# A Macaron block on one core: z of three batches read feature by token instead of turned on TensorE

## The edit

In passes 1, 2 and 3 nothing is normalised in token layout and nothing is turned. A second input holds x with features on the partitions. Mean and deviation of the 1,024 tokens are written to DRAM one value each, and read back to all 128 partitions as rows of 1,024; VectorE subtracts and multiplies them over the whole batch, and ScalarE copies the product once, as the high part, with the sum for the router. The loads of x of batches 2 and 3 and of the rope table move behind this in SyncE's queue. The ticks of all jobs are set anew; of that table only some lines are shown.

```diff
+LOADED_PASSES = (1, 2, 3)
...
-        "f_norm": {1: 189, 2: 389, 3: 809, 4: 1149, 5: 1509, 6: 1829, 7: 2166},
-        "f_route": {1: 249, 2: 509, 3: 949, 4: 1189, 5: 1549, 6: 1860, 7: 2186},
+        "f_norm": {4: 1168, 5: 1515, 6: 1889, 7: 2169},
+        "f_route": {1: 308, 2: 594, 3: 942, 4: 1182, 5: 1524, 6: 1902, 7: 2185},
...
-        "f_turn": {1: 220, 2: 426, 3: 820, 4: 1140, 5: 1506, 6: 1826, 7: 2150},
-        "f_split_w1": {1: 310},
+        "f_turn": {1: 270, 2: 522, 3: 863, 4: 1174, 5: 1506, 6: 1845, 7: 2122},
+        "f_split_w1": {1: 282},
...
-        "c_pre_out": {0: 342, 1: 349, 2: 374, 3: 385, 4: 497, 5: 503, 6: 509, 7: 565},
-        "f_load": {1: 310, 2: 601, 3: 966, 4: 1207, 5: 1572, 6: 1896, 7: 2206},
+        "c_pre_out": {0: 6, 1: 139, 2: 330, 3: 466, 4: 475, 5: 565, 6: 700, 7: 715},
+        "f_load": {1: 8, 2: 809, 3: 1396, 4: 1578, 5: 2005, 6: 2319, 7: 2344},
+        "x_load": {2: 2, 3: 5},
+        "c_rope": {0: 4},
+        "f_feat": {2: 223, 3: 1139},
+        "f_rows_out": {1: 1, 2: 7, 3: 760},
+        "f_rows_in": {1: 3, 2: 163, 3: 1261},
...
+        spread = sb("spread", [P, 2, N])
+        rows_of = nc.dram_tensor("rows_of", [B, 2, NT, P], F32, kind="Internal").ap()
...
+            def load_feat(q):
+
+                sp.wait_ge(f_turned, 1)
+                if q >= 2:
+                    sp.wait_ge(zlo_ready, q + 1)
+                sp.dma_start(f_tok[:, :, :].rearrange("p t d -> p (t d)"), x_feat[q]).then_inc(x_feat_in, 16)
+
+            def rows_out(q):
+
+                with nc.allow_non_contiguous_dma(reason="one value per token"):
+                    sp.wait_ge(f_aggr_done, NT * (q + 1))
+                    sp.dma_start(rows_of[q, 0].rearrange("t p -> p t"), f_mv[:, :, 0]).then_inc(means_out, 16)
+                    sp.wait_ge(f_rstd_done, q + 1)
+                    sp.dma_start(rows_of[q, 1].rearrange("t p -> p t"), f_rstd[:, :]).then_inc(rstds_out, 16)
+
+            def rows_in(q):
+
+                i = loaded_z(q + 1)
+                sp.wait_ge(means_out, 16 * i)
+                sp.wait_ge(rstds_out, 16 * i)
+                if i > 1:
+                    sp.wait_ge(z_scaled, i - 1)
+                sp.dma_start(spread[:, :, :], rows_of[q].rearrange("k t p -> k (t p)").unsqueeze(0).broadcast_to([P, 2, N])
+                             ).then_inc(spread_in, 16)
...
-            load_x(2)
-            load_x(3)
-            sp.dma_start(rope_sb[:, :, :], rope.rearrange("k p n -> p k n")).then_inc(rope_in, 16)
+            load_feat(1)
...
             def turn_z(q):
 
-                act.wait_ge(f_turned, q + 1)
+                f_feat = f_tok[:, :, :].rearrange("p t d -> p (t d)")
+                if q in LOADED_PASSES:
+                    act.wait_ge(z_scaled, loaded_z(q + 1))
+                    act.wait_ge(logits_up, q)
+                    if q >= 2:
+                        act.wait_ge(hid_up, SLOTS * (q - 1))
+                    nc.scalar.activation(z_hi[:, q % 2, :], f_feat, ACT.Copy, accum_out=zsum[:, 0:1]).then_inc(zhi_ready, 1)
+                    return
+                act.wait_ge(f_turned, turned_z(q + 1))
                 act.wait_ge(logits_up, q)
...
             def pre_norm(q):
-                free = take_aux(zt_ready, q, q)
-                turn(lambda t: f_tok[:, t, :], free, f_norm_done, NT * q).then_inc(f_turned, 1)
+                free = take_aux(zt_ready, turned_z(q + 1) - 1, turned_z(q + 1) - 1)
+                turn(lambda t: f_tok[:, t, :], free, f_norm_done, normed(q)).then_inc(f_turned, 1)
 
             def pre_route(q):
 
-                pe.wait_ge(zt_ready, q)
+                if q in LOADED_PASSES:
+                    pe.wait_ge(zhi_ready, q + 1)
+                else:
+                    pe.wait_ge(zt_ready, turned_z(q + 1) - 1)
...
             def pass_normalise(q):
+                if q in LOADED_PASSES:
+                    i = loaded_z(q + 1)
+                    z = f_tok[:, :, :].rearrange("p t d -> p (t d)")
+                    dve.wait_ge(x_feat_in, 16 * i)
+                    dve.wait_ge(spread_in, 16 * i)
+                    V.tensor_tensor(z, z, spread[:, 0, :], ALU.subtract).then_inc(z_centred, 1)
+                    dve.wait_ge(z_centred, i)
+                    V.tensor_tensor(z, z, spread[:, 1, :], ALU.mult).then_inc(z_scaled, 1)
+                    return
...
```

More of the change, by code:

```diff
@@ L59 @@
-        "y_turn_y": {5: 2206, 6: 2426, 7: 2600},
+        "f_norm": {4: 1168, 5: 1515, 6: 1889, 7: 2169},
+        "f_route": {1: 308, 2: 594, 3: 942, 4: 1182, 5: 1524, 6: 1902, 7: 2185},
+        "m_norm": {0: 482, 1: 897, 2: 1233, 3: 1478},
+        "m_dt": {0: 666, 1: 1039, 2: 1345, 3: 1761},
+        "m_v": {0: 702, 1: 1065, 2: 1397, 3: 1817},
+        "m_gate": {0: 911, 1: 1288, 2: 1583, 3: 1935},
+        "m_heads": {0: 973, 1: 1300, 2: 1660, 3: 2051},
+        "m_out": {0: 989, 1: 1332, 2: 1721, 3: 2053},
@@ L60 @@
+        "y_turn_y": {5: 2226, 6: 2370, 7: 4037},
     },
     "dve": {
[L62 to L76, removed]
[3 rows of a table removed]
-        "m_silu": {0: 611, 1: 998, 2: 1329, 3: 1658},
@@ L81 @@
[L81 to L95, removed]
+        "c_split_rest": {0: 1, 1: 5},
@@ new lines @@
+        "c_proj": {0: 4},
+        "c_pre_lo": {0: 6, 1: 8, 2: 9, 3: 13, 4: 16, 5: 20, 6: 52, 7: 120},
+        "c_mixer": {0: 21},
+        "f_stats": {1: 2, 2: 7, 3: 41, 4: 938, 5: 1443, 6: 1806, 7: 2391},
+        "f_normalise": {1: 10, 2: 23, 3: 677, 4: 1100, 5: 1482, 6: 1827, 7: 2440},
+        "f_scale_w2": {0: 3, 1: 18, 2: 491, 3: 1118, 4: 1493, 5: 1773, 6: 2292, 7: 2906},
+        "f_split_z": {1: 12, 2: 449, 3: 910, 4: 1293, 5: 1641, 6: 2107, 7: 2787},
+        "f_route": {1: 11, 2: 262, 3: 813, 4: 1268, 5: 1623, 6: 1909, 7: 2473},
@@ new lines @@
+        "f_split_w1": {1: 14},
+        "f_coef": {1: 15, 2: 479, 3: 1090, 4: 1486, 5: 1637, 6: 2266, 7: 2810},
+        "f_bias": {5: 1802, 6: 2737, 7: 3670},
+        "m_stats": {0: 19, 1: 640, 2: 1044, 3: 1457},
+        "m_normalise": {0: 22, 1: 694, 2: 1277, 3: 1481},
+        "m_clip": {0: 39, 1: 769, 2: 1306, 3: 1487},
[3 rows of a table added]
+        "m_silu": {0: 281, 1: 911, 2: 1325, 3: 1701},
+        "m_silu_lo": {0: 458, 1: 923, 2: 1359, 3: 1803},
+        "m_decay": {0: 530, 1: 1080, 2: 1467, 3: 1822},
+        "m_dstep": {0: 691, 1: 1243, 2: 1517, 3: 1936},
@@ new lines @@
+        "m_carry": {0: 598, 1: 1108, 2: 1480, 3: 1970},
+        "m_cos": {0: 688, 1: 1104, 2: 1477, 3: 1830},
+        "m_sin": {0: 531, 1: 1102, 2: 1532, 3: 1884},
+        "m_u": {0: 692, 1: 1219, 2: 1614, 3: 2003},
+        "m_u2": {0: 698, 1: 1265, 2: 1630, 3: 2187},
+        "m_scan": {0: 733, 1: 1300, 2: 1653, 3: 2265},
+        "m_scan2": {0: 773, 1: 1313, 2: 1668, 3: 2275},
+        "m_gated": {0: 906, 1: 1319, 2: 1770, 3: 2301},
+        "m_add": {0: 914, 1: 1329, 2: 1801, 3: 2383},
+        "s_lo": {40: 1798, 41: 1804, 42: 1805, 44: 1878, 45: 1907, 46: 2220, 48: 2296, 49: 2309, 50: 2392, 51: 2412,
+            52: 2688, 53: 2738, 54: 2808, 55: 2882, 56: 2931, 57: 3412, 58: 3414, 59: 3491, 60: 4077},
@@ L96 @@
+        "y_update": {0: 17, 1: 519, 2: 931, 3: 1429, 4: 1673, 5: 3095, 6: 3550, 7: 4261},
     },
     "act": {
-        "c_split_rest": {0: 19, 1: 60},
-        "c_pre_hi": {0: 170, 1: 180, 2: 190, 3: 300, 4: 413, 5: 448, 6: 456, 7: 464},
-        "c_proj_hi": {0: 290},
-        "f_turn": {1: 220, 2: 426, 3: 820, 4: 1140, 5: 1506, 6: 1826, 7: 2150},
-        "f_split_w1": {1: 310},
-        "f_tanh": {1: 340, 2: 746, 3: 933, 4: 1333, 5: 1616, 6: 1946, 7: 2180},
-        "f_split_w2": {5: 1660, 6: 1984, 7: 2300},
@@ L105 @@
[L105 to L113, removed]
@@ L114 @@
-        "s_hi": {40: 1693, 41: 1706, 42: 1740, 44: 1813, 45: 1893, 46: 1906, 48: 1976, 49: 2020, 50: 2100,
-            51: 2130, 52: 2140, 53: 2213, 54: 2226, 55: 2260, 56: 2290, 57: 2340, 58: 2413, 59: 2426, 60: 2460},
-        "y_out": {5: 1992, 6: 2310, 7: 2540},
+        "c_split_rest": {0: 1, 1: 63},
+        "c_pre_hi": {0: 122, 1: 139, 2: 157, 3: 193, 4: 339, 5: 371, 6: 463, 7: 511},
+        "c_proj_hi": {0: 82},
+        "f_turn": {1: 270, 2: 522, 3: 863, 4: 1174, 5: 1506, 6: 1845, 7: 2122},
@@ new lines @@
+        "f_split_w1": {1: 282},
+        "f_tanh": {1: 338, 2: 578, 3: 1012, 4: 1428, 5: 1547, 6: 1944, 7: 2181},
+        "f_split_w2": {5: 1670, 6: 1973, 7: 2289},
+        "m_scale": {0: 445, 1: 875, 2: 1209, 3: 1456},
+        "m_tap": {0: 481, 1: 904, 2: 1248, 3: 1488},
+        "m_silu": {0: 599, 1: 987, 2: 1306, 3: 1625},
+        "m_silu_hi": {0: 621, 1: 993, 2: 1336, 3: 1711},
+        "m_dt": {0: 675, 1: 1019, 2: 1340, 3: 1757},
+        "m_residual": {0: 742, 1: 1118, 2: 1406, 3: 1635},
@@ L117 @@
+        "m_swap": {0: 692, 1: 1044, 2: 1379, 3: 1813},
+        "m_decay": {0: 834, 1: 1184, 2: 1553, 3: 1949},
+        "m_gate": {0: 905, 1: 1264, 2: 1607, 3: 1965},
+        "s_hi": {40: 1675, 41: 1713, 42: 1750, 44: 1820, 45: 1844, 46: 1928, 48: 1971, 49: 2032, 50: 2076, 51: 2119,
```

(72 more changed lines are left out.)

## The program it belongs to

```python
x = L0_attn_x                                   # 4 x 1024 x 128
x = x + 0.5 * ffn(layernorm(x), ...)            # first FFN: passes 0 to 3
x = x + mixer(layernorm(x), ...)
x = x + 0.5 * ffn(layernorm(x), ...)            # second FFN: passes 4 to 7

def layernorm(x, eps=1e-5):
    return (x - mean(x, -1)) / sqrt(var(x, -1) + eps)

def ffn(h, ...):                                # per batch
    router_logits = h.mean(axis=1) @ gate_w     # 8 experts, the best 2 are taken
    ...
    y = gelu(h @ w1[e] + b1[e]) @ w2[e] + b2[e] # 128 -> 512 -> 128
```

## Where the time went without the edit

| | before |
|---|---|
| time, median of 3 runs (lowest to highest) | 259.08 us (259.01 to 259.12) |
| span of the profiled execution, first to last instruction | 257.3 us |
| TensorE matmuls busy | 250.5 us, 97% of the span |
| VectorE busy | 211.1 us, 82% |
| ScalarE busy | 195.1 us, 76% |
| share of TensorE in the chain that ended last | 92% |
| granted TensorE clock, mean | 1.000 |
| copy of z to the high part on ScalarE, line 574, one | 1.06 us |

### One profiled run, no edit

One profiled execution on the slowest core, in us unless ns is written; L12 is line 12 of the kernel. 1 busy time (PEld: TensorE's weight loads), 2 busy tenths in 40 slices (PEclk: granted clock), 3 DMA queues, 4 the chain that ended last, 5 costly groups with the idle time before them and its releaser, 6 DMA issues.

```text
span 257.3 us, 4589 instructions
## 1 busy us (share of the span) xinstructions
PE 250.5 (97%) x1530; PEld 217.0 (84%) x1530; DVE 211.1 (82%) x536; ACT 195.1 (76%) x236; POOL 82.8 (32%) x90
## 2 busy tenths in 40 slices
PE   7999999999999999999999999999999999999994
PEld 6889999998898879899879899888678687887894
DVE  4666578798589799999999999999999997675622
ACT  1364665866999877959848989999989957979550
POOL 5244207900029601886502947400306002000000
PEclk9999999999999999999999999999999999999999
DMA  6799559847000275521600700700006000670032
GB/s 161 239 281 325 83 151 316 208 168 255 12 3 1 28 127 195 60 25 36 234 0 0 85 0 0 248 0 0 0 8 243 0 0 3 181 210 17 0 84 83
DMA packets 21975, 26.18 MB, mean 102 GB/s; under 512 B 1280, under 2 KB 17152, under 8 KB 21952
## 3 DMA queue, kind: packets, MB, share of 16 engines
q1 hardware_dynamic: 15312, 22.39, 26.5%
q0 software_dynamic: 5280, 2.88, 9.3%
q10 hardware_dynamic: 1360, 0.62, 0.9%
HBM read 16.98 MB, written 6.29 MB: 90 GB/s over the span
## 4 chain that ended last, share of the span: by engine, by line
PE 92%; DMA 2%; ACT 2%; DVE 2%; issue 1%; SPq 0%; DVEq 0%; ACTq 0%
PE hid_ps L845 33%; PE y_ps L873 28%; PE y_ps L898 11%; PE aux_ps L984 6%; PE aux_ps L940 4%; PE aux_ps L1016 3%; PE aux_ps L1005 3%; PE y_ps L917 1%; PE aux_ps L965 1%; DMA xt<-x_dram 1%; ACT hid L639 1%; DMA m_tok<-wpack_dram 1%; ACT late L729 1%; PE y_ps L1028 1%; DVE f_stat L1097 1%
## 5 line engine op out<-in xcount | busy, mean ns | idle before, releaser
L845 PE MATMUL hid_ps<-z_hi,w_parts 128*128 128x512 f32 x256 | 84.0, 410 | 0.2 <-ACT w_parts L592 0.2
L873 PEld LDWEIGHTS y_ps<-w_sb,hid 128*128 128x128 f32 x640 | 77.1, 192 | 4.4 <-issue 1.3
L873 PE MATMUL y_ps<-w_sb,hid 128*128 128x128 f32 x640 | 78.2, 275 | 0.4 <-ACT hid L639 0.4
L639 ACT ACTIVATE hid<-hid_ps,w_sb 128x1024 f32<-128x1024 f32 x56 | 61.9, 1109 | 16.7 <-PE hid_ps L845 16.4
L845 PEld LDWEIGHTS hid_ps<-z_hi,w_parts 128*128 128x128 f32 x256 | 45.3, 189 | 9.3 <-issue 1.4
L845 PE MATMUL hid_ps<-z_lo,w_parts 128*128 128x512 f32 x128 | 40.1, 394 | 0.0
L1231 DVE TENSOR_TENSOR hid_lo<-hid,hid_hi 128x1024 fp32r<-128x1024 f32 x19 | 22.9, 1219 | 7.8 <-ACT hid_hi L646 7.8
L845 PEld LDWEIGHTS hid_ps<-z_lo,w_parts 128*128 128x128 f32 x128 | 24.1, 188 | 5.6
L646 ACT ACTIVATE hid_hi<-hid 128x1024 fp32r<-128x1024 f32 x19 | 19.6, 1055 | 1.3 <-PE y_ps L898 1.2
L486 POOL TENSOR_SCALAR bias_tok<-w_sb,coef 128x128 f32<-128x128 f32 x10 | 7.2, 728 | 39.3 <-DMA w_sb<-wpack_dram 25.4
L1118 DVE TENSOR_SCALAR f_tok<-xt,f_mv,f_rstd 128x128 f32<-128x128 f32 x64 | 17.7, 350 | 2.0 <-POOL f_rstd L464 1.9
(11 more groups left out here) (147 smaller groups left out, 460.5 us busy)
## 6 DMA issues: line engine op xcount, KB each, us to landing
w_parts<-w_split SPq DMA_DIRECT2D x12, 512.0 KB, 3.6
w_split<-mix_tmp SPq DMA_DIRECT2D x8, 512.0 KB, 4.8
w_sb<-wpack_dram SPq DMA_DIRECT2D x9, 322.5 KB, 3.9
xt<-bias_tok POOLq DMA_DIRECT2D x5, 512.0 KB, 6.8
late<-wpack_dram SPq DMA_DIRECT2D x2, 1024.0 KB, 7.1
w_sb<-wpack_dram SPq DMA_DIRECT2D x6, 258.5 KB, 4.5
xt<-x_dram SPq DMA_DIRECT2D x3, 512.0 KB, 8.5
out_dram<-xt SPq DMA_DIRECT2D x3, 512.0 KB, 3.2
```

Of the source, the lines that this page charges most:

```text
L639: nc.scalar.activation(hid[:, slot % HBUF, :], hid_ps[:, slot % 2, :], ACT.Gelu, bias=bias).then_inc(hid_ready, 1)
L845: last = nc.tensor.matmul(hid_ps[:, slot % 2, cols], w, z[:, q % 2, cols], start=first, stop=end)
L873: last = nc.tensor.matmul(y_ps[:, cols], hid[:, slot % HBUF, cols], w_sb[:, q % 2, k, W2_AT + f * P:W2_AT + (f + 1) * P], start=t == 0 and ...
```

## A guess before measuring

TensorE was taken to bound the kernel, its chain of waits running through its matmuls almost without a gap. The sum was 259.08 - 2.61 (three turns) + 0.3 (stall) = 256.8 us, between 255.8 and 259.7 us.

## Timing with the edit

The changed kernel takes 282.27 us (median of 4 runs, 281.47 to 283.19) against 259.04 us before on the same chip: 8.95% longer, with an interval of 8.74% to 9.16%. The profiled run took 283.19 us with a span of 281.0 us; before, the span was 257.3 us. The holes that make the difference lie in the first 90 us. Two of the kernels under "The experiments" have one run each that took over 1.5% longer than their fastest (271.07 us with the longer pieces, 277.23 us with the writes on another queue); without it their medians are 265.48 and 273.06 us in place of 266.04 and 273.4 us.

The account below looks back on a forecast made before the run.

Parts of the forecast that it names:

- the price of a write: Batch 1's deviation, ready at about 18.5 us, goes to DRAM as 1,024 single values: 1.7 us, 4 to 6 with fixed part.
- The read back: 1 MB comes back from DRAM to all partitions in 5 to 7 us, so values are there between 27.5 and 31.5 us.
- z of batch 1: Ready at 31 to 35 us, before the eighth up-projection at 32.9 us; a stall of 0 to 2 us, taken as 0.3.
- Batches 2 and 3 have tens of microseconds: The longer way to z over DRAM has tens of microseconds to spare in batches 2 and 3, but not in batch 1.
- The gain: Three turns of z, batches 1, 2 and 3 in the first FFN, leave TensorE's chain: 0.87 us each, 2.61 us in all.
- The rival named: Slow writes or a queued spread make z of batch 1 and that pass's weights 4 us late: 260.5 us; slower 0.25.

## Afterwards

### Why the prediction was wrong

The forecast was 256.8 us, faster by about 1%, and the kernel came out at 282.27 us.

**The main cause is the six writes of 1,024 single values to DRAM.** They go out in pairs, means and deviations, one pair for each of batches 1 to 3. The same changed kernel without these writes took 261.71 us: they and what waits for their landing cost 20.6 of the 23.2 us, and three holes in TensorE's work went with them. Added alone to the kernel before, they brought it from 259.16 to 283.84 us; with the same bytes in 128 pieces of 32 bytes in place of 1,024 of 4 it took 261.51 us.

**The step that failed is the price of a write.** It was put at 4 to 6 us, from 27 ns for an average packet of another queue times 64 packets for each of 16 engines, and as a delay of batch 1 alone. A write took 10.5 to 14.4 us to land. The read back was put at 5 to 7 us and took 8.0. So z of batch 1, forecast for 31 to 35 us, was there at 41.3 us, and TensorE waited 8.7 us for it where 0 to 2 were forecast. The step had also taken the transfer as its own affair. But with the first pair of writes under way, a load of 512 KB of x, issued just behind them at 18.73 us, landed only after 12.72 us, and from 22 to 24 us the DMA moved 0 to 1 GB/s.

**"Batches 2 and 3 have tens of microseconds" was beside the point.** Their z came in time, and the second and third pair of writes cost time by what they kept back. The output bias of batch 0 is added to x by a transfer on GpSimd's queue, issued at 39.34 us during the second pair. It took 15.76 us (median of such transfers: 6.8 us before, 8.1 us in the change without its writes), and TensorE waited 4.1 us for the x that it updates. During the third pair, a write of split weights took 11.8 us to count as landed, and the weights of pass 2, which must wait for it, came late: 5.6 us. With the 8.7 us of batch 1 the three holes make 18.4 us.

**The clock was left out.** In the first of these holes TensorE stood idle from about 32.6 to 41.3 us, and its granted clock fell to 0.50, the lower of its two levels, 1.2 GHz; over 36 to 46 us the mean was 0.51. Sixteen matmuls of a down-projection took 3.15 us right after the second hole, against 1.95 us at full clock. The busy time grew by 5.3 us with 24 matmuls fewer. Some 4.5 us of this went with the writes: the change without them, at a mean clock of 1.000, kept TensorE busy for 251.3 us in place of 255.8.

**The order was counted as free.** With the new order alone, and z made the old way, the kernel took 262.56 us, 3.3 us more than before. In that run 2.0 us of it lie in two groups of eight transposes that begin while VectorE is still normalising their tiles, and take 2.04 and 2.03 us in place of 1.04. One job of VectorE had to stand four places earlier in that run than in the change, so the share of the order in the change is not measured to the tenth; where the rest of it comes from stays open.

**The gain was there, but smaller.** Three turns at 0.87 us were to give 2.61 us. Between the new order with turns (262.56 us) and the new order without turns and without writes (261.71 us) lie 0.85 us; 1.7 us went from the busy time, and 0.7 us came back as idle time. So the 23.2 us divide into 3.3 for the order, 0.85 gained and 20.6 for the writes. Each is the difference of two of the same times, so that they add up to the whole is no check on them.

**The rival named had the right cause and a small part of its size.** It said that slow writes of single values, or a spread queued behind other loads, would put z of batch 1 4 us late and end at 260.5 us: 1.4 us above the kernel before. It, too, looked only at the chain to z and not at the transfers beside it.

### What to carry to other kernels

Look at the pieces of a transfer and not only at its bytes. A write of 4 KB took 10.5 to 14.4 us in 1,024 pieces of 4 bytes and 1.4 to 6.7 us in 128 pieces of 32 bytes, while 512 KB of output in 1,024 pieces of 512 bytes landed in 3.2 us. Where values are spread over partitions, a layout of the tile can let each partition write one run, and the reader takes care of the order. That has a price too: read in permuted order, the two passes of VectorE took 2.06 and 2.16 us in place of 1.23 each, and the changed kernel with such runs, at 266.04 us, was still 2.65% slower than the kernel before. The rule agrees with the Trainium skill, "DMA: Bandwidth & Descriptors", section "Rules for kernel authors", which says that a last dimension that isn't contiguous becomes one descriptor per element and should be rearranged; in the changed kernel packets under 512 B rose from 1,280 to 7,616, and without the six writes of 1,024 values there were 1,376. Before adding a transfer with many pieces, ask what else is under way on any queue at that time and who waits for that, since the added transfer is paid for there.

### What was not expected of the hardware

A write of 4 KB in 1,024 pieces took 10.5 to 14.4 us to land, longer than a spread read of 1 MB (8.0 us at the median). The share of time in which the DMA engines are recorded as busy does not tell it: from 23 to 24 us of the changed kernel it was 0.00 while a load of 512 KB, issued at 18.73 us, waited, and from 44 to 48 us, with the second pair of writes under way, it was 3.07 to 4.22, with 10 to 56 GB/s moved. So look at the GB/s beside the share, and at what is issued and has not landed. What the engines wait for inside (the receipts of the writes, or something in the memory), and whether the size of the pieces or their place in DRAM brings it about, no run here shows.

On ScalarE's queue, added to the kernel before, the six writes cost about 14 us although nothing but the end of the kernel waited for them. The Trainium skill, "DMA: Bandwidth & Descriptors", section "Issuing engines are not separate DMA queues", says that transfers issued by any engine run on the same 16 DMA engines; that run agrees: a load of 512 KB issued on SyncE's queue at 64.48 us took 11.73 us to land, against 3.6 us at the median before, and a GELU on ScalarE waited 8.61 us for another of SyncE's loads.
